# Rotation from one projection, token-by-token normalisation in the routing, and first loads beside the first norm

### What does this kernel compute?

```python
def _lora_proj(x, W, A, Bm):
    return x @ W.T + x @ A.T @ Bm.T * LORA_SCALE

def _rope(x, cos_h, sin_h):
    x1, x2 = (x[..., ::2], x[..., 1::2])
    return jnp.concatenate([x1 * cos_h - x2 * sin_h, x1 * sin_h + x2 * cos_h], axis=-1)

q = _rope(_lora_proj(x, Wq, qA, qB) by heads); k = _rope(_lora_proj(x, Wk, kA, kB) by heads)
attn = softmax(q k^T / sqrt(64)); out = _lora_proj(attn v, Wo, oA, oB)

def _sinkhorn(logits, n_iters=6):          # logits: batch, 16 experts, tokens
    for _ in range(n_iters):
        t = t - logsumexp(t, axis=-2, keepdims=True)   # over the experts
        t = t - logsumexp(t, axis=-1, keepdims=True)   # over the tokens
    return jnp.exp(t)
gates, idx = top_k(_sinkhorn(gate_logits / exp(log_temp)), CAP)
```

### Which lines change?

1. Rotation: the channels of a head stand in one order only. One projection per unit is multiplied with the cosines into one tile, and with the sines in four blocks of 32 rows, each written to its partner's rows of another tile: two blocks one step after the first product and two blocks three steps after. The sum stays on GpSimd; the rounding is one ScalarE pass less, and the low part is subtracted on GpSimd. Jobs stand every four steps for the most part; tiles for units are three deep; three of eight row divisions are on ScalarE. The weights of a group go from 896 to 448 columns.
2. Routing: in the first five iterations the maximum over tokens is taken over the eight tiles first, then by one transpose, is broadcast by a matmul and subtracted, and the sum over tokens is taken by VectorE over tiles and by a matmul with ones over partitions. The sixth iteration is as before.
3. Start: input, constants and the attention's weights are issued together in the first norm's phase; the statistics wait for the input alone. The conversions come behind the norm on VectorE.
4. End: the last addition and the store are in four parts in one phase.

```diff
-def layer_norm(S, src):
+def layer_norm(S, src, loads=(), casts=()):
...
+        if loads:
+            @block.sync
+            def _(sp):
+                for n, (to, at) in enumerate(loads):
+                    sp.dma_start(to, at).then_inc((src_landed, constants_landed, landed)[min(n, 2)], 16)
+                sp.wait_ge(src_landed, 16)
+                sp.wait_ge(constants_landed, 16)
+                sp.wait_ge(landed, 16 * (len(loads) - 2))
...
+            if loads:
+                dve.wait_ge(src_landed, 16)
...
-    rope = [[("rope", w, u, f) for u in range(6) for f in range(2)] for w in range(WINDOWS)]
+    rope = [[("rope", w, u) for u in range(6)] for w in range(WINDOWS)] + [[None] * 6]
+    total, at = WINDOWS * STEPS, {-1: [("lora", 0, 0)] + rope[0][:3]}
...
         if w == 0:
+            jobs = {1: u3, 5: ("value", 0), 6: value, 7: u4, 11: u5, 15: n0, 19: n1, 23: n2, 27: n3, 31: ("lora", 0, 1)}
         elif w % 2:
+            jobs = {1: u4, 5: u5, 9: ("lora", w // B + 1, 0) if value else None, 11: n0, 15: value, 16: out[0], 17: out[1],
+                    19: n1, 23: n2, 27: n3}
         else:
+            jobs = {1: u4, 5: u5, 9: n0, 13: value, 15: out[0], 17: out[1], 19: n1, 23: n2, 27: n3, 31: ("lora", w // B, 1)}
...
+        sums_at.setdefault(s + 3 if s >= 0 else s, []).append(n)
+        highs_at.setdefault(s + 5 if s >= 0 else s, []).append(n)
+        lows_at.setdefault(s + 5 if s >= 0 else s, []).append(n)
...
-        return s % 4 == 1
+        return s % 8 in (1, 4, 6)
...
             def high(u):
-                scale, parts = targets(u)
                 act.wait_ge(summed, u + 1)
-                act.activation(R.t_hi[:, u % 2, :], R.t_cos[:, u % 2, :], ACT.Copy, scale=scale).then_inc(hi_done, 1)
-                for ch, hi, lo in parts:
-                    ins = act.activation(hi, R.t_cos[ch, u % 2, :], ACT.Copy, scale=scale)
-                ins.then_inc(copied, 1)
+                for rows, hi, lo in targets(u):
+                    ins = act.activation(hi, R.t_cos[rows, u % 3, :], ACT.Copy)
+                ins.then_inc(hi_done, 1)
...
+            def turn_part(job, blocks):
+
+                u = unit_no[job[1:]]
+                for i in blocks:
+                    src, to = slice(32 * i, 32 * i + 32), slice(32 * (i ^ 1), 32 * (i ^ 1) + 32)
+                    ins = dve.scalar_tensor_tensor(R.t_sin[to, u % 3, :], PS[src, bank_of(job), :], scale_of(job),
+                                                   R.sinT[src, job[2] % 2 * HALF:(job[2] % 2 + 1) * HALF], ALU.mult, ALU.mult)
+                return ins
...
+                for job in at.get(s - 3, ()) if s > 2 else ():
+                    if job[0] == "rope":
+                        turn_part(job, (2, 3)).then_inc(job_read, 1)
+                for job in at.get(s - 1, ()) if s > 0 else ():
+                    if job[0] == "rope":
+                        turn_part(job, (0, 1))
+                for job in at.get(s, ()):
+                    read(job)
+                    if s < 0 and job[0] == "rope":
+                        turn_part(job, (0, 1, 2, 3)).then_inc(job_read, 1)
...
+            def low(u):
+
+                pool.wait_ge(hi_done, u + 1)
+                for rows, hi, lo in targets(u):
+                    for own in (sums, rows_divided, lows):
+                        if own.n:
+                            own.wait()
+                    lows.link(pool.tensor_tensor(lo, R.t_cos[rows, u % 3, :], hi.bitcast(F32), ALU.subtract))
...
+                    if it < SINK - 1:
+                        a.mark(act.activation(dA[:], tA[:], ACT.Exp))
+                        act.wait_ge(tp, 3 * it + 3)
+                        a.mark(act.activation(collog[:], psS, ACT.Ln))
...
                     if it < SINK - 1:
+                        ch.link(dve.tensor_tensor(t3, t3, wide(mA), ALU.subtract))
+                        dve.tensor_reduce(colmax[:], tA[:].rearrange("p j r -> p r j"), AX, ALU.max).then_inc(bc, 1)
+                        dve.wait_ge(tp, 3 * it + 1)
+                        dve.tensor_reduce(maxB[:], psC, AX, ALU.max).then_inc(bc, 1)
+                        dve.wait_ge(tp, 3 * it + 2)
+                        dve.tensor_tensor(tA[:], tA[:], psv.unsqueeze(1).to_broadcast([P, NT, R]), ALU.subtract).then_inc(to_act, 1)
+                        k += 1
+                        dve.wait_ge(from_act, k)
+                        dve.tensor_reduce(colsum[:], dA[:].rearrange("p j r -> p r j"), AX, ALU.add).then_inc(bc, 1)
+                        k += 1
+                        dve.wait_ge(from_act, k)
+                        ch.link(dve.tensor_tensor(tA[:], tA[:], collog[:].unsqueeze(1).to_broadcast([P, NT, R]), ALU.subtract))
```

More of the change, by code:

```diff
@@ L88, in link @@
         self.wait()
[L91 to L98, removed]
-def layer_norm(S, src):
-    with phase(S, 6) as (block, (dve_done, var_ready, std_ready, xn_ready, tp_ready, tp_read)):
+def layer_norm(S, src, loads=(), casts=()):
+    with phase(S, 10) as (block, (dve_done, var_ready, std_ready, xn_ready, tp_ready, tp_read, src_landed, constants_landed, landed,
+                                  cast)):
+        if loads:
[6 more added lines that the diff above has]
+                sp.wait_ge(landed, 16 * (len(loads) - 2))
         @block.vector
@@ L119, in _ @@
                                   ALU.subtract, ALU.mult).then_inc(xn_ready, 1)
+            if loads:
+                dve.wait_ge(constants_landed, 16)
+            for to, at in casts:
+                dve.tensor_copy(to, at).then_inc(cast, 1)
         @block.tensor
         def _(pe):
+            if loads:
+                pe.wait_ge(constants_landed, 16)
             for g in range(TT // 4):
@@ L810, in wide_jobs @@
 def wide_jobs():
-    rope = [[("rope", w, u, f) for u in range(6) for f in range(2)] for w in range(WINDOWS)]
-    total, at = WINDOWS * STEPS, {-1: [("lora", 0, 0), ("lora", 0, 1)] + rope[0][:6]}
-    odd = list(range(1, STEPS, 2))
+    rope = [[("rope", w, u) for u in range(6)] for w in range(WINDOWS)] + [[None] * 6]
+    total, at = WINDOWS * STEPS, {-1: [("lora", 0, 0)] + rope[0][:3]}
     for w in range(WINDOWS):
-        g, nxt = w // 2, rope[w + 1] if w + 1 < WINDOWS else []
-        value = [("value", w + 1)] if nxt else []
-        out = [("out", w - 1, i) for i in range(2)] if w else []
+        (u3, u4, u5), (n0, n1, n2, n3) = rope[w][3:], rope[w + 1][:4]
+        value, out = ("value", w + 1) if w + 1 < WINDOWS else None, [("out", w - 1, i) for i in range(2)]
         if w == 0:
-            todo = rope[0][6:] + [("value", 0), ("lora", 0, 2)] + value + nxt + [("lora", 1, 0), ("lora", 1, 1)]
-            slots = list(range(1, 22)) + [29, 31]
+            jobs = {1: u3, 5: ("value", 0), 6: value, 7: u4, 11: u5, 15: n0, 19: n1, 23: n2, 27: n3, 31: ("lora", 0, 1)}
         elif w % 2:
-            todo = ([("lora", g, 2)] if g else [nxt.pop(0)]) + nxt[:5] + value + out + nxt[5:]
-            slots = odd
-        else:
[L828 to L833, removed]
+            jobs = {1: u4, 5: u5, 9: ("lora", w // B + 1, 0) if value else None, 11: n0, 15: value, 16: out[0], 17: out[1],
+                    19: n1, 23: n2, 27: n3}
+        else:
+            jobs = {1: u4, 5: u5, 9: n0, 13: value, 15: out[0], 17: out[1], 19: n1, 23: n2, 27: n3, 31: ("lora", w // B, 1)}
+        for s, job in jobs.items():
+            if job:
+                at[w * STEPS + s] = [job]
     at[total + NT + LATE + 2] = [("out", WINDOWS - 1, i) for i in range(2)]
@@ L845, in wide_heads @@
     lead = len(at[-1])
-    units = [job[1:3] for job in order if job[0] == "rope" and job[3] == 1]
+    units = [job[1:3] for job in order if job[0] == "rope"]
     unit_no = {u: n for n, u in enumerate(units)}
-    done_at = [step_of["rope", *u, 1] for u in units]
+    done_at = [step_of["rope", *u] for u in units]
     sums_at, highs_at, lows_at = {}, {}, {}
     for n, s in enumerate(done_at):
[L851 to L854, removed]
+        sums_at.setdefault(s + 3 if s >= 0 else s, []).append(n)
+        highs_at.setdefault(s + 5 if s >= 0 else s, []).append(n)
+        lows_at.setdefault(s + 5 if s >= 0 else s, []).append(n)
     def item(s):
@@ L878, in targets, with low_parts, scale_of @@
         if k < 2:
-            return 1.0, [(slice(0, P), R.Kh[:, b, n], R.Kl[:, b, n])]
-        return HD ** -0.5, [(slice(HD * i, HD * (i + 1)), R.Qw[0:HD, REP * b + k // 2 * 2 - 2 + i, n],
-                             R.Qw[HD:P, REP * b + k // 2 * 2 - 2 + i, n]) for i in range(2)]
+            return [(slice(0, P), R.Kh[:, b, n], R.Kl[:, b, n])]
+        halves, h0 = (slice(0, HD), slice(HD, P)), REP * b + k // 2 * 2 - 2
+        return [(halves[i], R.Qw[halves[i], h0 + i, n], R.Qw[halves[1 - i], h0 + i, n]) for i in range(2)]
+    def low_parts(u):
+        return sum(len(targets(n)) for n in range(u + 1))
+    def scale_of(job):
+        return 1.0 if job[2] < 2 else HD ** -0.5
     def columns(job):
-        _, w, k, f = job
```

(134 more changed lines are left out.)

22 lines of the change are left out of this document (9 added, 13 removed).

### What did one profiled run look like?

How to read it: one execution, slowest core, us unless ns; L and a number is a source line. 1 busy time by engine, 2 the same in 40 slices (tenths; PEclk the granted TensorE clock), 3 DMA queues, 4 the chain that set the end, 5 groups by cost and what they waited for, 6 DMA issues and landing times. The chain is left out here.

```text
span 2786.2 us, 37366 instructions
## 1 busy us (share of the span) xinstructions
PE 2224.0 (80%) x13838; PEld 1285.9 (46%) x13838; DVE 1588.6 (57%) x3402; ACT 1437.1 (52%) x2136; POOL 804.1 (29%) x384
## 2 busy tenths in 40 slices
PE   4999999999999718499619485999979425999888
PEld 2656666666666415333315243344347212444357
DVE  4777777776776445411355444777433685777324
ACT  2666676666766351388542243455642312555541
POOL 2677777776776201322001203100000022000000
PEclk8899999999999858699759696899989656999999
DMA  2000000000000130321310312211010002210000
GB/s 71 8 1 1 3 8 1 3 8 1 1 3 1 53 103 1 81 67 35 100 56 1 93 33 56 61 36 36 2 31 1 1 0 70 64 36 19 1 31 16
DMA packets 41660, 82.91 MB, mean 30 GB/s; under 512 B 10744, under 2 KB 18472, under 8 KB 37320
## 3 DMA queue, kind: packets, MB, share of 16 engines
q1 hardware_dynamic: 41480, 80.52, 10.7%
HBM read 66.11 MB, written 13.63 MB: 29 GB/s over the span
## 5 line engine op out<-in xcount | busy, mean ns | idle before, releaser
L685 ACT ACTIVATE probs<-psum_banks 128x1024 f32<-128x1024 f32 (+3 forms) x608 | 474.3, 826 | 367.2 <-PE psum_banks L550 260.0
L1096 POOL TENSOR_SCALAR l0a_rows<-l0a_rows,l0a_rinv 128x1024 f32<-128x1024 f32 x192 | 562.2, 2935 | 253.5 <-DVE l0a_rinv L1074 253.3
L758 DVE TENSOR_REDUCE neg_max<-psum_banks 128x1 f32<-128x512 f32 (+3 forms) x672 | 398.8, 658 | 201.4 <-PE psum_banks L583 149.7
L1062 DVE TENSOR_REDUCE l0a_nmax<-psum_banks 128x1 f32<-128x1024 f32 x256 | 312.9, 1222 | 208.7 <-PE psum_banks L955 208.0
L545 PE MATMUL psum_banks<-q_stack,k_stack 75*128 75x512 bf16 (+7 forms) x1216 | 324.9, 345 | 74.5 <-ACT probs L685 25.6
L1009 ACT ACTIVATE l0a_rows<-psum_banks,l0a_nmax 128x1024 f32<-128x1024 f32 x256 | 285.9, 1117 | 81.8 <-DVE l0a_nmax L1062 79.3
L579 PE MATMUL psum_banks<-k_stack,q_stack 72*128 72x128 bf16 (+3 forms) x1024 | 250.3, 328 | 78.1 <-DMA q_stack<-q_parts 66.5
L969 PE MATMUL psum_banks<-packed,l0a_rows 128*128 128x128 f32 x2048 | 267.7, 274 | 7.8 <-POOL l0a_rows L1096 6.3
L954 PE MATMUL psum_banks<-l0a_kh,l0a_qw 128*128 128x512 f32 x512 | 257.4, 503 | 6.1 <-DVE l0a_qw L1030 5.8
L969 PEld LDWEIGHTS psum_banks<-packed,l0a_rows 128*128 128x128 f32 x2048 | 237.9, 141 | 52.5 <-POOL l0a_rows L1096 11.5
L567 PE MATMUL psum_banks<-probs,v_ones 128*32 128x512 f32 (+3 forms) x2432 | 245.8, 520 | 7.5 <-ACT o_sum L654 6.5
(11 more groups left out here) (270 smaller groups left out, 3420.9 us busy)
## 6 DMA issues: line engine op xcount, KB each, us to landing
q_stack<-q_parts SPq DMA_DIRECT2D x96, 192.0 KB
k_stack<-k_parts SPq DMA_DIRECT2D x72, 192.0 KB
qkv<-in_l0f_w SPq DMA_DIRECT2D x6, 1024.0 KB, 5.3
q_parts<-parts SPq DMA_DIRECT2D x24, 256.0 KB
k_parts<-parts SPq DMA_DIRECT2D x24, 256.0 KB
moe_b<-in_l0f_b SPq DMA_DIRECT2D x32, 128.0 KB, 4.7
l1f_w<-in_l1f_w SPq DMA_DIRECT2D x16, 256.0 KB, 4.9
moe_w<-in_l0f_w SPq DMA_DIRECT2D x2, 1024.0 KB, 5.5
```

What stands on the lines that cost most here:

```text
L685: act.activation(S.Pt[:, U % PBUFS, 2 * half:2 * half + 2, c0:HALF], PS[:, bank:bank + 2, c0:HALF], ACT.Exp).then_inc(exp_done, 1)
L758: dve.tensor_reduce(out, scores, AX, ALU.max, negate=True).then_inc(job_read, 1)
L1062: dve.tensor_reduce(R.nmax4[:, s % 4:s % 4 + 1], scores(s), AX, ALU.max, negate=True).then_inc(max_done, 1)
L1096: pool.tensor_scalar(R.Pr[:, s % RING, :], R.Pr[:, s % RING, :], R.rinv4[:, s % 4:s % 4 + 1], None, ALU.mult).then_inc(pool_normed, 1)
```

### How long did it take before?

| | before |
|---|---|
| median of 3 runs | 2785.84 us (2783.7 to 2789.19) |
| the profiled execution | 2787.93 us, its span 2786.2 us |
| PE busy | 2224.0 us (80%) |
| DVE busy | 1588.6 us (57%) |
| ACT busy | 1437.1 us (52%) |
| POOL busy | 804.1 us (29%) |
| mean granted TensorE clock | 0.882 |

### What happened to the run time?

Change in run time: -3.3%.

| | before | after |
|---|---|---|
| median | 2787.52 us (2783.7 to 2789.27, 4 runs) | 2692.38 us (2690.79 to 2702.17, 4 runs) |
| ratio | | 0.9668, 95% interval 0.9642 to 0.9694 |
| profiled execution | 2787.93 us, span 2786.2 us | 2702.17 us, span 2700.5 us |

The kernel became 95 us faster by the medians; the interval of the ratio is 85 to 100 us. The two profiled spans are 85.7 us apart.

The account below looks back on a forecast made before the run. TensorE was taken as the limit in the steady rotary attention. Attention 27 us net, routing 22, start 14 and end 2 sum to 65 us saved, giving 2721 us, range 2700 to 2746.

Parts of the forecast that it names:

- the attention: Rotary attention: 31 us from fewer projections and 2 from smaller LoRA products, less 4 for waits and 2 for run-up.
- narrower LoRA products: Rotary attention: smaller LoRA products on TensorE save 2 us.
- The discount for the first steps: Attention's start: 48 projections, about 41 us, counted as 31; three precede the scores, some six fall where TensorE isn't full.
- The waits: Rotary attention: 4 us taken back for waits, with VectorE and GpSimd near 90% where units stand every four steps.
- The routing: Two routings, five iterations each: row subtraction to token subtraction goes from 7.3 to about 5.0 us, saving 22 us.
- The start: Kernel start: waiting for the input alone moves the first projection from 35.59 to 21, saving 14 us.
- The end: Kernel end: the store in quarters behind the additions saves 2 us.
- The longer run-up to the first score: Ahead of the attention's first score: 2 us taken back from the gain.
- The way to the other side: Attention: GpSimd subtractions over 2.5 us each, rows late to transposes, 80 us more, kernel 2800 us; chance of slower 0.03.

### Why was the prediction wrong in size?

The direction was right, the size was not: 65 us were forecast, 95 measured (ratio 0.9668, interval 0.9642 to 0.9694), and 2692 us lies below the range of 2700 to 2746.

**The main cause of the gain.** In the rotary attention TensorE is full (198 of 200 us in a stretch of its steady part, before and after), and the change takes 45 of 90 projections of 0.85 us out of its steps. Shown: with each of the 45 computed twice and nothing else altered, the attention took 882.3 us from first score to next norm for 846.5, and the kernel 2731.9 us for 2692.4. The rotation part alone, on the kernel before, brought 44 us. It depends on where the new VectorE work stands: with the four 32-row products of a unit at once, at the same sum, the kernel took 2759.0 us, and the attention was longer (916.3 us) than before the change (896.6).

**The step that failed: the attention, 29 us forecast, 50.1 measured.** The 29 us were 31 for projections and 2 for narrower LoRA products, less 4 for new waits.

- *The discount for the first steps.* I priced all 48 projections at 41 us and took off three that stand ahead of the first score and six in the first ten steps, where TensorE "isn't yet full". Nine of 48 at that price are 8 us, which leaves 33; I wrote 31, and the other 2 us have no reason. Six was wrong too: before the change six projections stand in those ten steps, after it two, so four fall away. And TensorE was not far from full there, 31.1 us busy in the 35.8 us that follow the first score, at a granted clock of 0.69 (PE in the first column behind the length, clock behind the engines):

```profile
53.85:89.60 35.75, 31.09 (x95) 21.82 (x96) 23.35 (x33) 19.09 (x31) 24.56 (x10) 0.69 0.00 1
```

  After the change the same ten steps take 31.4 us, so the projections there did pay. All 45 of the steps are 38 us at 0.85; put back into the changed kernel they cost 35.8 us. The seven of the first window (the first 32 steps) cost only 3.5 us of it together, but not by lying in idle time, which stayed (6.4 us without them, 6.8 with them): the granted clock up to the end of that window was 0.90 without them and 0.94 with them. That is 5 to 7 us of the miss.
- *The waits, with the wrong sign.* I took back 4 us for new waits, as VectorE and GpSimd were to come near 90%. There were new ones (4.5 us for the exponential ahead of the scores), but more went away: TensorE's time without work in the attention went from 20.9 to 17.5 us. Of the 50.1 us, 38.3 are the projections and 2.9 the narrower LoRA products (6.1 us busy before, 3.2 after). That leaves about 9 us, for -4 forecast: 3.4 us are the time without work, and 5 or 6 us are busy time of TensorE that isn't divided further. About 3 of the 9 us stand in the first window, which got 14.6 us shorter, with 11 projections fewer (18 to 7, 9.4 us) and one LoRA product of 2.0 us moved behind it; the granted clock was 0.90 there before and after. Equal attention code took 95.8 to 98.2 us for that window in three kernels, so this figure is good to 1 or 2 us. The longest single wait of TensorE there is 3.5 us, for VectorE's cosine product, which stands behind 2.4 us of subtractions of an earlier unit. Behind it matmuls take 0.62 us for 0.40, at a granted clock that was 1.00 from 63.6 to 68.5 us and 0.50 from 76 to 88 us:

```profile
67.99 0.40 PE L955 MATMUL psum_banks<-l0a_kl,l0a_qw 128*128 128x512 f32 x1
71.87 1.12 PE L927 MATMUL psum_banks<-x_norm_t,l0a_w 128*128 128x512 f32 x2 [3.49 <-DVE l0a_tc L1049]
...
73.07 0.62 PE L955 MATMUL psum_banks<-l0a_kl,l0a_qw 128*128 128x512 f32 x1
```

  That wait is gone after the change, but it isn't the gain: others came in its place, and in the first ten steps TensorE has no work for 6.3 us, for 4.7 before. What fell is the time without work in the rest of the first window, from 3.1 to 0.1 us (before, then after):

```profile
89.60:167.50 77.90, 74.83 (x378) 45.97 (x377) 60.93 (x93) 53.69 (x90) 53.17 (x22) 1.00 0.02 7
...
71.80:139.60 67.80, 67.72 (x364) 44.18 (x365) 60.60 (x95) 52.95 (x86) 57.44 (x28) 0.98 0.00 1
```

  Fewer projections aren't what ended the waits: with each computed twice, TensorE had no work for 17.9 us of the attention, hardly more than 17.5. Which of the other parts did it (tiles three deep, jobs four steps apart, subtractions on GpSimd, more divisions on ScalarE) was not tried, but for the last: with one division of four on ScalarE as before, the attention took 6.2 us more.

**What held.** The routing was forecast at 22 us (7.3 to 5.0 us an iteration); the traces show 7.27 to 4.97 and 22.6 us, and with the old routing put back 22.8 us return in the trace and the kernel took 2719.8 us. On the table load inside that step, the Trainium skill, "ScalarE: Activation LUTs", section "What ACT_TABLE_LOAD costs", states about 1283 ns for the load and about 1380 ns for a drain with it. The first agrees with this trace (1.28 us); the second isn't seen here, as the logarithm starts 1.32 us after the load began. The start was forecast at 14 us and gave 16.1, since the input alone had landed at 7.58 us. The end was forecast at 2 us and gave 2.0. Start and end were not run by themselves; their sizes are read from the two traces. The longer run-up to the first score was forecast at 2 us and was 2.7.

**What the forecast can't answer for.** The terms of the change add up to 88 us in the traces (the parts that the change leaves alone took 2.4 us longer in them); the medians show 95. In seven profiled executions (before, after, and five kernels with a part of the change altered) the code from the second routing's top 8 to the token mixing of the fourth block, the same in all, took 731.4 to 738.5 us, with the changed kernel's profiled execution at the upper end. That one execution took 2702.17 us and the other three 2690.8 to 2693.9. The 7 us between the terms and the median are of that size. What makes executions differ wasn't tested.

**The way to the other side** was that subtractions on GpSimd would cost over 2.5 us each and make rows late. They took 1.27 us, and even with 32 more divisions on GpSimd (one of four on ScalarE as before) the kernel took 2699.0 us. The real way there was one that the forecast didn't have: with the four VectorE products of a unit not spread over the steps, the attention lost 20 us instead of winning 50.

### What carries over to other kernels?

Where one engine is full, price the work taken from it at its full rate, also in the filling phase: the projections put back there didn't lie in TensorE's idle time, which was 6.4 us without them and 6.8 with them. The other engines' sums say only that new work can fit; whether it does depends on what stands behind each piece in the engine's order, so cut it into pieces no longer than the slack ahead of the instruction that the full engine waits for (here two products of 0.69 us at a time left TensorE full, and four at once made the attention 1.5 us longer for each unit). And work moved off an engine can end waits as well as make them, so a deduction for waits needs a row of its own: 4 us were taken off here, and TensorE's time without work fell by 3.4.

### What did the runs show of the hardware?

- A product over 32 partitions costs what one over 128 does: 0.69 us for 32x512 and 0.67 for 128x512, both with one operand in PSUM. Rotating in four blocks is thus four times the price on VectorE.
- Two engines seem to have slowed each other in the kernel before. VectorE's subtraction with both operands in SBUF took 0.69 us in the median and up to 1.68, and GpSimd's division 2.85 in the median and up to 3.34; all 41 divisions that took over 2.9 us ran beside such a subtraction. No run separated the two, so this is read from the overlap alone. After, with that subtraction on GpSimd and VectorE's products reading PSUM, no division took over 2.86 us. The subtraction before:

```profile
L1030 DVE SCALAR_TENSOR_TENSOR l0a_qw<-l0a_tc,l0a_ts x64: 684/689/1682, 52.3 to 814.7; 64x512 fp32r<-64x512 f32 x64
```

  (ns: least, median, greatest.) The Trainium skill, "GPSIMD Engine Reference", section "1. Specifications", states that GpSimd's SBUF interfaces are shared with VectorE, with contention for VectorE instructions with two SBUF inputs; these rows agree.
- A VectorE reduction that reads across tiles (128x256 to 128x32 with a stride) took 0.58 us, one that reads along the row (to 128x16) 0.42 us.
